# Eight x buffers, loops of eight expert blocks, and weight splits moved within the drain

**Trace summary.** The page is one execution under the profiler, slowest core; times in us unless marked ns, Lnnn a source line. Parts: engine busy times, 40 slices in busy tenths (PEclk is TensorE's granted clock), DMA queues, the critical chain, the costliest instruction groups (busy, mean ns, idle before and its releaser), DMA issues. The chain is left out here.

```text
span 1850.6 us, 38337 instructions
## 1 busy us (share of the span) xinstructions
PE 1662.9 (90%) x10530; PEld 1271.7 (69%) x10531; DVE 1233.3 (67%) x2778; ACT 938.8 (51%) x1538; POOL 928.8 (50%) x844
## 2 busy tenths in 40 slices
PE   3789898999999999999998629999999999999997
PEld 2457666667676666666666427777877777787776
DVE  3568899999999999999998654434444343434443
ACT  2467777777778787878786722121212212121221
POOL 4365767676767676767674332232222323232222
PEclk8799999999999999999999859999999999999999
DMA  5446454536363635454544142323323233332322
GB/s 168 103 115 167 111 142 102 145 97 149 99 148 100 147 100 141 105 136 115 127 118 149 41 169 41 50 50 50 52 50 50 50 50 50 49 53 50 49 50 41
DMA packets 144479, 174.75 MB, mean 94 GB/s; under 512 B 18096, under 2 KB 128944, under 8 KB 139440
## 3 DMA queue, kind: packets, MB, share of 16 engines
q1 hardware_dynamic: 118128, 137.94, 29.5%
q0 software_dynamic: 25728, 35.67, 11.0%
q10 hardware_dynamic: 576, 0.56, 0.1%
HBM read 102.98 MB, written 70.59 MB: 94 GB/s over the span
## 5 line engine op out<-in xcount | busy, mean ns | idle before, releaser
L701 POOL DMA_INDIRECT out_rows<-ysb,xb x136 | 212.0, 1559 | 538.3 <-DVE ysb L1294 510.9
L927 ACT COPY gu_T<-ps_sm 128x512 f32<-128x512 f32 x136 | 79.9, 587 | 585.5 <-PE ps_sm L1546 585.5
L971 DVE TENSOR_REDUCE mx<-ps_sm 128x2 f32<-128x512 f32 x512 | 330.6, 676 | 30.0 <-PE ps_sm L1389 28.8
L1269 DVE CAST xb_T<-ps_sm 128x256 fp32r<-128x256 f32 x136 | 57.7, 424 | 421.7 <-PE ps_sm L1564 421.7
L741 ACT ACTIVATE att_mem<-ps_st 128x1024 f32<-128x1024 f32 x256 | 262.6, 1039 | 71.9 <-PE ps_st L1370 71.2
L1574 PE MATMUL ps_job<-wd_all,gu_T 128*128 x1088 | 257.2, 379 | 0.8 <-ACT gu_T L927 0.8
L1537 PE MATMUL ps_st<-wg_high,xb_T 128*128 x544 | 215.2, 436 | 20.2 <-issue 17.7
L1389 PE MATMUL ps_sm<-scores_mem 96*128 96x256 bf16 x1024 | 183.5, 281 | 32.8 <-DVE mx L971 16.8
L1574 PEld LDWEIGHTS ps_job<-wd_all,gu_T 128*128 128x128 f32 x1088 | 196.0, 190 | 22.1 <-issue 1.0
L1555 PE MATMUL ps_st<-wu_high,xb_T 128*128 x544 | 203.7, 415 | 0.0
L596 POOL TENSOR_TENSOR mid_mem<-stage_mem 128x512 f32<-128x512 f32 x64 | 81.2, 1268 | 234.3 <-ACT stage_mem L728 230.0
(11 more groups left out here) (155 smaller groups left out, 3267.3 us busy)
## 6 DMA issues: line engine op xcount, KB each, us to landing
scores_mem<-k_parts SPq DMA_DIRECT2D x384, 64.0 KB, 4.4
xb<-sorted_rows SPq DMA_DIRECT2D x136, 136.0 KB, 2.1
k_parts<-stage_mem SPq DMA_DIRECT2D x32, 384.0 KB, 2.8
q_parts<-stage_mem SPq DMA_DIRECT2D x32, 384.0 KB, 3.1
scores_mem<-q_parts SPq DMA_DIRECT2D x32, 384.0 KB, 4.5
stage_mem<-in_xT SPq DMA_DIRECT2D x32, 256.0 KB, 5.0
scores_mem<-q_parts SPq DMA_DIRECT2D x32, 256.0 KB, 5.3
mid_mem<-in_xT SPq DMA_DIRECT2D x32, 256.0 KB, 4.9
```

Source lines behind the costliest of these rows:

```text
L701: pool.indirect_dma_start(out=out, out_offset=bass.IndirectOffsetOnAxis(ap=xb[:, n.par, ROW_ID:ROW_ID + 1].bitcast(U32), axis=0), in_=ysb[ ...
L971: v.tensor_reduce(mx[:, :, h], ps_sm[h % 2][:], AX.X, ALU.max).then_inc(v_max.sem, 1)
```

**Starting point.**

- time, median of 3 runs: 1855.36 us (1855.26 to 1858.52)
- profiled execution: time, span: 1852.46 us, 1850.6 us
- TensorE (PE) busy: 1662.9 us, 90%
- VectorE (DVE) busy: 1233.3 us, 67%
- ScalarE (ACT) busy: 938.8 us, 51%
- GpSimd (POOL) busy: 928.8 us, 50%

**Reference program.**

```python
x = x + attn(cond(x, cond_1024, ...), ...)          # x: 32 batches x 256 tokens x 256
# cond2: sigmoid gates, normalised, cumulative sums along the tokens -> hidden
def ffn(hidden, gate_w, gate_proj_w, up_proj_w, down_proj_w):   # 8 experts, 2 of them per token
    x = hidden.reshape(-1, 256)                                  # 8192 tokens
    probs = softmax(x @ gate_w)
    topk_w, topk_idx = top_k(probs, 2)
    topk_w = topk_w / sum(topk_w)
    combine = zeros((T, 8)).at[arange(T)[:, None], topk_idx].add(topk_w)
    for e in range(8):
        g = silu(x @ gate_proj_w[e])       # 256 -> 512
        u = x @ up_proj_w[e]               # 256 -> 512
        out = out + (g * u @ down_proj_w[e]) * combine[:, e:e + 1]
    return out
x = x + ffn(cond2(x, ...), ...)
```

**Change tried.**

`XBUF` goes from 4 to 8: eight places for x blocks, and a turn and a loop body of eight blocks on every engine. Both 4 and 8 give 136 blocks; the loop is repeated 33 times before and 16 times after. Within the drain the first `gate_high` and the pieces `gate_low` 0 to 3 stand earlier in their steps, and `up_low(0)` stands behind the block tables. `NB - 1 + 4`, `+ 5`, `+ 6` are successive steps of the drain.

```diff
-XBUF = 4
+XBUF = 8
 BLOCKS = 2 * TOKENS // P + NE - 1
 NBLK = -(-BLOCKS // XBUF) * XBUF
...
     # ScalarE, step()
                 exp(n("exp7"), 7)
+                if s.i is None and s.offset == NB - 1 + 4:
+                    gate_high(0)
                 query(n("a_q"))
...
                 retention(n("ln"))
                 if s.i is None and s.offset == NB - 1 + 4:
-                    gate_high(0)
                     gate_high(1)
                     gate_high(2)
...
     # VectorE, step()
                 add_decayed(n("hf"))
-                if s.i is None and s.offset == NB - 1 + 6:
-                    up_low(0)
                 row_max(n("rm15"), 15)
...
                 reciprocal(n("gsum2"), 1)
+                if s.i is None and s.offset == NB - 1 + 5:
+                    gate_low(3)
                 row_max(n("rm2"), 2)
...
                 take_ranks(n("ranks"))
+                if s.i is None and s.offset == NB - 1 + 4:
+                    gate_low(0)
+                    gate_low(1)
                 new_info(n("info"))
-                if s.i is None and s.offset == NB - 1 + 5:
-                    gate_low(3)
...
                 cumulate(n("cum"))
+                if s.i is None and s.offset == NB - 1 + 4:
+                    gate_low(2)
                 last_rest(n("sq2"), q_rest, q_split, a_q1, v_q)
                 row_max(n("rm10"), 10)
                 residual(n("resid"))
...
                 cumulate_info(n("hs"))
-                if s.i is None and s.offset == NB - 1 + 4:
-                    gate_low(0)
-                    gate_low(1)
-                    gate_low(2)
...
     # VectorE, behind the block tables
+            up_low(0)
             up_low(1)
             up_low(2)
             def ffn(n_x, n_g, n_d):
```

**After the run.** Change in run time: -1.7%.

The changed kernel takes 1824.17 us (median of four runs, 1821.24 to 1827.05), against 1855.46 us before. The ratio is 0.9828, with a 95% interval of 0.9807 to 0.9848, so it is 31 us faster. Its profiled execution takes 1821.24 us, with a span of 1819.3 us against 1850.6 us. TensorE's busy time goes from 1662.9 to 1652.3 us, 10.6 us less, and VectorE's from 1233.3 to 1233.1 us. The other 20.7 us of the span that went were idle time of TensorE. Nearly all of the 10.6 us went in the expert blocks (709.1 us before, 698.6 us after), with the same matmuls and a granted clock of 1.00 in both, so they are waiting too, recorded as part of matmuls.

The account below looks back on a forecast made before the run. After the pipeline TensorE was taken to bound the kernel. From 1855.4 us, 10 us for loop ends and 8 us for the drain came off, giving 1837.4 us; predicted 1837 us, between 1829 and 1848 us.

Parts of the forecast that it names:

- The forecast of faster: For the whole kernel: chances 0.91 faster, 0.05 within 0.2%, 0.04 slower.
- the deeper x buffer: In the expert blocks: more x places bring nothing by themselves, because steady blocks show no wait for x.
- The ends of loops: In the expert blocks: 17 of 33 loop ends go, each worth 0.54 to 0.68 us; 10 us taken.
- The drain: Ahead of the first block: moving weight pieces out of VectorE's chain hides up to 11.2 us; 8 us counted.
- up to 1 us each: In the drain: two moved pieces may push new_info and residual on VectorE back by up to 1 us each.
- The strongest way to a slower time: Stops at loop ends double (16 x 1.08 = 17.3 us, no gain) and moved pieces add 2 x 2.28 us: 1860 us.

**Why the prediction was too small.**

The forecast of faster was right; the size was not: 18 us forecast, 31 us measured, so that the time came out below the range. For the expert blocks 10 us were forecast and 25 us came; for the drain ahead of them 8 us were forecast, and 5 to 6 us came.

**The main cause was ruled out in one sentence.** The prediction said that the deeper x buffer brings nothing by itself, because steady blocks show no wait for x. That step failed. The waits of the matmuls showed none, but the waits of the weight loads of the same engine showed 15.0 us for x in 47 stops (1120 to 1800 us). The main cause of the measured gain is that x rows no longer arrive too late. A load into one of four places had to wait until the add of the block four before had landed, so that x came 10.4 to 10.6 us after the transposes of two blocks before, against 10.32 us of work in two plain blocks; with eight places it came 20 us ahead of its use. With loops of four and four places kept, and each place only made free earlier, the kernel took 1830.43 us against 1854.38 us, and its blocks took 706.0 us in place of 727.0 us, 21.0 of the 25.1 us that the change took from them. With loops of eight but four places the kernel took 1848.15 us, and the blocks 719.9 us; eight places in place of these four took another 17.9 us from the blocks. The two blocks whose timeline the prediction counted were the plain one of 5.15 us and the one with the loop's end; the block ahead of these, which took 5.30 us on the mean, was not among them.

**The ends of loops: right in number, wrong in what their price hangs on.** The prediction took 17 ends away at 0.54 to 0.68 us, 10 us in all. Loops of eight with four places gave 7.1 us in the blocks, less than the 9.2 us at the low end, since the waits for x grew; and the price was read as a constant of the loop. It hung on x: a block with an end took 0.80 us more than a plain one before, 0.49 us after, and 0.34 us where loops of four had x on time. Once x is on time, fewer ends are worth only 706.0 - 702.0 = 4.0 us.

**The drain: the right mechanism, with 8 us forecast.** The prediction hid 11.2 us of weight pieces and took off about 3 us for what they push back. With the moved pieces alone the kernel took 1849.3 us against 1854.38 us, and the first x load came 5.3 us earlier after the last exponential. The trace of the changed kernel shows two losses, both where a moved piece stands beside GpSimd's work. Before:

```profile
1037.76 1.28 POOL L597 TENSOR_TENSOR mid_mem<-att_mem,mid_mem 128x512 f32<-128x512 f32 x1
1039.12 0.61 POOL L642 TENSOR_TENSOR att_mem<-mid_mem 128x256 f32<-128x256 f32 x1
1041.57 0.17 DVE L1031 COPY lg<-ps_job 128x16 f32<-128x16 f32 x1 [0.31 <-PE ps_job L1449]
1041.89 0.63 PE L1337 MATMUL ps_job<-small_sb,mid_mem 128*128 128x128 f32 x4 [0.36 <-DVE lg L1031]
1062.58 1.26 POOL L629 TENSOR_TENSOR mid_mem<-mid_mem 128x512 f32<-128x512 f32 x1 [11.93 <-DVE mid_mem L1012]
```

and after:

```profile
1036.48 1.27 POOL L596 TENSOR_TENSOR mid_mem<-att_mem,mid_mem 128x512 f32<-128x512 f32 x1 [0.98 <-DVE att_mem L942]
1037.72 3.31 POOL L597 TENSOR_TENSOR mid_mem<-att_mem,mid_mem 128x512 f32<-128x512 f32 x1
1041.11 2.54 POOL L642 TENSOR_TENSOR att_mem<-mid_mem 128x256 f32<-128x256 f32 x1
1043.61 0.61 POOL L643 TENSOR_TENSOR att_mem<-mid_mem 128x256 f32<-128x256 f32 x1
1043.89 0.16 DVE L1032 COPY lg<-ps_job 128x16 f32<-128x16 f32 x1
1044.19 1.09 PE L1338 MATMUL ps_job<-small_sb,mid_mem 128*128 128x128 f32 x4 [2.84 <-DVE lg L1032]
1059.56 3.17 POOL L629 TENSOR_TENSOR mid_mem<-mid_mem 128x512 f32<-128x512 f32 x1 [6.96 <-DVE mid_mem L1013]
```

First, the first two pieces took 3.3 us each in turn, in place of 2.3 us. VectorE's copy `lg` stands behind them and came 2.3 us later, and TensorE waited for it. TensorE then ran at a granted clock of 0.67 on the mean (1044.1 to 1049.2 us; it fell to 0.5, the level of 1.2 GHz, at 1044.1 us, at the end of the wait of 2.84 us), where the same work before had the full clock, and four matmuls took 1.09 us in place of 0.63 us. So VectorE's residual of the last batch, which comes behind these matmuls, started at 1049.21 us, 3.4 us later than before (1045.78 us); the prediction allowed up to 1 us each for it and for one other operation. Second, GpSimd's operation of 1059.56 us ran beside the fourth piece and took 3.17 us in place of 1.26 us: VectorE's reciprocal ahead of it started 3.0 us earlier than before, and VectorE's next operation that waits for GpSimd only 1.1 us earlier. 11.2 us less 3.4 and 1.9 us leaves 5.9 us, near the 5.3 us measured.

The Trainium skill, page "SBUF — State Buffer", section "SBUF: two separate sides", says that VectorE and GpSimd share one port pair as an exclusive lock, which a VectorE operation with two SBUF inputs takes for its whole length against a GpSimd operation that reads SBUF. By that rule the loser waits for the other's end, and the lengthening of both, 1.9 to 2.0 us for GpSimd's three operations and 1.0 us for each of the two pieces, agrees with it. That these two losses are the missing 3 us is read from the traces; no kernel with the pieces elsewhere was run, so the shares of the collision and of the clock in the first are not shown.

**The strongest way to a slower time** was that a body twice as long doubles the stop at each end, and that the moves hurt. With x late in both, a block with an end took 0.80 us more than a plain one in loops of four and 0.82 us more in loops of eight; with x on time it was 0.34 and 0.49 us. Nothing near a doubling showed, and the moves gained.

**What to carry to other kernels.**

When a pipelined engine shows no idle time before an operation, look at the waits of its other part (here the weight loads) before you say that its input comes in time, and compute the ring, that is, the cycle in which a buffer place is used, released and filled again: from the use of a place through its release to the next landing, against the work that the places cover. Here that was 10.5 us against 10.32 us, a shortfall of under 2% that cost 21 us over 136 blocks: most of it at the ends of loops, which took 0.80 us with x late and 0.34 us with x on time. Work moved into idle time of one engine should be checked against its neighbour: pieces on VectorE put beside GpSimd's operations went with longer times of both (3.3 us in place of 2.3 us, and 3.31 us in place of 1.28 us).

**What the runs showed of the hardware.**

- The end of a hardware loop on TensorE is not a fixed stall: the sequencer needed 2.1 to 2.3 us from the branch to the first weight load behind it, two table loads of 0.30 to 0.47 us each among it, and between 1.2 and 1.7 us of this lay under matmul work already queued.
- The first table load behind the branch took 0.47 us on the mean in the changed kernel, against 0.31 us in the kernel before and 0.30 us in loops of eight with four places. The cause stays open.
- Where a piece of `tensor_tensor` of 128x2048 on VectorE ran beside GpSimd's `tensor_tensor`, GpSimd's 128x512 operations took 3.17 and 3.31 us in place of 1.26 and 1.28 us, and its 128x256 operation 2.54 us in place of 0.61 us.
